# Table weights decoded as one fp32 sum, split into two fp16 parts in the last four attention steps

### What is the reference?

```python
def _L1_ffn_ref(x, lut, gate_idx, up_idx, down_idx):
    def _ghost_linear(x, idx, lut):
        w = lut[idx]
        return jnp.einsum('bsh,oh->bso', x, w)
    gate = _ghost_linear(x, gate_idx, lut)
    up = _ghost_linear(x, up_idx, lut)
    h = jax.nn.silu(gate) * up
    return _ghost_linear(h, down_idx, lut)
...
    scores = jnp.einsum('bhid,bhjd->bhij', q, k) + _alibi_mask(s, NUM_HEADS)[None]
    attn = jax.nn.softmax(scores, axis=-1)
    ctx = jnp.einsum('bhij,bhjd->bhid', attn, v)
```

### Which lines change?

Before, each step decodes two fp16 one-hots, one with the high and one with the low part of the table entry, and adds them to two fp16 sums. After, each step makes one fp32 one-hot and adds it to one fp32 sum, which takes the same space. In the last four steps (entry 15, one chunk each), the add writes the finished chunk into the one-hot's buffer, ScalarE copies it as fp16 into the high part, and VectorE subtracts that to get the low part; both parts lie over the space of the sum's chunk, one behind the other. The chunks are cut at columns 1072, 2192 and 3264, so that no weight tile lies across a cut.

```diff
-DCHUNK = IDXW // 4
+DCUTS = (0, 1072, 2192, 3264, IDXW)
+DCHUNK = max(b - a for a, b in zip(DCUTS, DCUTS[1:]))
...
-    wdec_hi = decoded("wdec_hi", [P, IDXW], F16)
-    wdec_lo = decoded("wdec_lo", [P, IDXW], F16)
+    wdec = decoded("wdec", [P, 2 * IDXW], F16)
+    wsum = layout(DEC)("wsum", [P, IDXW], F32)
...
-    onehot = st1("onehot", [P, 2, DCHUNK], F16)
+    onehot = st1("onehot", [P, DCHUNK], F32)
...
 (ScalarE, at the end of its step)
+                if isinstance(m, int) and m == LUTN - 1:
+                    a, w = 2 * DCUTS[r], DCUTS[r + 1] - DCUTS[r]
+                    act.wait_ge(s_dec, 2 * n - 2 + r)
+                    act.activation(wdec[:, a:a + w], onehot[:, 0:w], ACT.Copy).then_inc(s_wdhi, 1)
...
 (VectorE, before the steps)
-            v.tensor_copy(lut16[:], lutb[:, 0, :]).then_inc(s_lut, 1)
-            v.wait_ge(s_lut, 18)
-            v.tensor_copy(lutb[:, 1, :], lut16[:]).then_inc(s_lut, 1)
-            v.wait_ge(s_lut, 19)
-            v.tensor_tensor(lutb[:, 2, :], lutb[:, 0, :], lutb[:, 1, :], ALU.subtract).then_inc(s_lut, 1)
-            v.wait_ge(s_lut, 20)
...
             def decode_hot(n, m, r):
-                if isinstance(m, int) and m == FIRST:
+                w = DCUTS[r + 1] - DCUTS[r]
+                first = isinstance(m, int) and m == FIRST
+                if first:
                     v.wait_ge(s_idx, 17)
                 else:
-                    v.wait_ge(s_dec, 4 * n - 8)
-                for part in range(2):
-                    out = onehot[:, part, :] if not (isinstance(m, int) and m == FIRST) else weights(part, r)
-                    v.tensor_scalar(out, idx16[:, r * DCHUNK:(r + 1) * DCHUNK],
-                                    entry[:, ds(m, 1)], lutb[:, 1 + part, ds(m, 1)], ALU.is_equal, ALU.mult
+                    v.wait_ge(s_dec, decoded_before(n, m, r))
+                out = wsum[:, DCUTS[r]:DCUTS[r + 1]] if first else onehot[:, 0:w]
+                v.tensor_scalar(out, idx16[:, DCUTS[r]:DCUTS[r + 1]], entry[:, ds(m, 1)], lutb[:, 0, ds(m, 1)],
+                                ALU.is_equal, ALU.mult).then_inc(s_dec, 1)
+
+            def decode_add(n, m, r):
+                if isinstance(m, int) and m == FIRST:
+                    return
+                w = DCUTS[r + 1] - DCUTS[r]
+                v.wait_ge(s_dec, decoded_before(n, m, r) + 1)
+                total = wsum[:, DCUTS[r]:DCUTS[r + 1]]
+                out = onehot[:, 0:w] if isinstance(m, int) and m == LUTN - 1 else total
+                v.tensor_tensor(out, total, onehot[:, 0:w], ALU.add).then_inc(s_dec, 1)
+
+            def decode_low(n, m, r):
+                if isinstance(m, int) and m == LUTN - 1:
+                    a, w = 2 * DCUTS[r], DCUTS[r + 1] - DCUTS[r]
+                    v.wait_ge(s_wdhi, r + 1)
+                    v.tensor_tensor(wdec[:, a + w:a + 2 * w], onehot[:, 0:w], wdec[:, a:a + w], ALU.subtract
                                     ).then_inc(s_dec, 1)
-
-            def decode_add(n, m, part, r):
-                if not (isinstance(m, int) and m == FIRST):
-                    w = weights(part, r)
-                    v.wait_ge(s_dec, 4 * n - 8 + 2)
-                    v.tensor_tensor(w, w, onehot[:, part, :], ALU.add).then_inc(s_dec, 1)
...
                 if not last:
-                    decode_add(n, m, 0, r)
+                    decode_add(n, m, r)
                 if values is not None:
                     v.wait_ge(s_vhi, n + 12)
...
                 if not last:
-                    decode_add(n, m, 1, r)
+                    decode_low(n, m, r)
```

More of the change, by code:

```diff
@@ L145, in build @@
     entry = new("entry", [P, LUTN], F32)
-    lutb = new("lutb", [P, 3, LUTN], F32)
-    lut16 = new("lut16", [P, LUTN], F16)
+    lutb = new("lutb", [P, 1, LUTN], F32)
     BIG = region(128 * 1024)
@@ L593, in build @@
     s_ent = [k.sem(f"ent{l}_in") for l in range(LE)]
-    s_dec = k.sem("decoded")
+    s_dec, s_wdhi = k.sem("decoded"), k.sem("decoded_hi")
     s_rows, s_bcol, s_dist, s_gob = (k.sem(n) for n in ("outb_in", "bias_cols", "dist", "gate_bias"))
@@ L775, in _, with step @@
             act.activation(idx16[:], idx32[:], ACT.Copy).then_inc(s_idx, 1)
-            def step(n, r, next_of, out_h, values, last, **_):
+            def step(n, r, m, next_of, out_h, values, last, **_):
                 if out_h is not None:
@@ L837, in _, with decoded_before @@
             v.wait_ge(s_lut, 17)
-            v.tensor_copy(lut16[:], lutb[:, 0, :]).then_inc(s_lut, 1)
-            v.wait_ge(s_lut, 18)
-            v.tensor_copy(lutb[:, 1, :], lut16[:]).then_inc(s_lut, 1)
-            v.wait_ge(s_lut, 19)
-            v.tensor_tensor(lutb[:, 2, :], lutb[:, 0, :], lutb[:, 1, :], ALU.subtract).then_inc(s_lut, 1)
-            v.wait_ge(s_lut, 20)
-            def weights(part, r):
-                return (wdec_hi, wdec_lo)[part][:, r * DCHUNK:(r + 1) * DCHUNK]
+            def decoded_before(n, m, r):
+                return 2 * n - 4 + (r if isinstance(m, int) and m == LUTN - 1 else 0)
@@ L1727, in build, with dec @@
     GW = KT * INTER
-    def dec(w, which, c, o):
+    def dec(which, c, o):
         if which < 2:
-            a = which * GW + c * INTER + o * P
-            return w[:, a:a + (P if o < IC - 1 else LASTI)]
-        return w[0:(P if c < IC - 1 else LASTI), 2 * GW + c * D:2 * GW + (c + 1) * D]
+            a, n, w = which * GW + c * INTER + o * P, P, (P if o < IC - 1 else LASTI)
+        else:
+            a, n, w = 2 * GW + c * D, (P if c < IC - 1 else LASTI), D
+        r = max(i for i in range(4) if DCUTS[i] <= a)
+        assert a + w <= DCUTS[r + 1]
+        a += DCUTS[r]
+        return tuple(wdec[0:n, a + part * (DCUTS[r + 1] - DCUTS[r]):a + part * (DCUTS[r + 1] - DCUTS[r]) + w]
+                     for part in range(2))
     with nc.Block() as block:
@@ L1844, in gate_up @@
                         split3(pe, bank[2 * which + oc % 2][0:w, :],
-                               [((dec(wdec_hi, which, c, oc), dec(wdec_lo, which, c, oc)),
+                               [(dec(which, c, oc),
                                  (hT_hi[:, c, ds(b * S, S)], hT_lo[:, c, ds(b * S, S)])) for c in range(KT)]
@@ L1858, in down @@
                             pairs.append(((mT_hi[0:w, oc, ds(tok, P)], mT_lo[0:w, oc, ds(tok, P)]),
-                                          (dec(wdec_hi, 2, oc, 0), dec(wdec_lo, 2, oc, 0))))
+                                          dec(2, oc, 0)))
                         ins = split3(pe, bank[6 + q][:, (t % 2) * D:(t % 2 + 1) * D], pairs)
```

### What does the profiler show before the change?

One profiled execution on the slowest core, in us unless ns is written; L12 is line 12 of the kernel. 1 busy time (PEld: TensorE's weight loads), 2 busy tenths in 40 slices (PEclk: granted clock), 3 DMA queues, 4 the chain that ended last, 5 costly groups with the idle time before them and its releaser, 6 DMA issues. The chain is left out here.

```text
span 1084.4 us, 21889 instructions
## 1 busy us (share of the span) xinstructions
PE 949.2 (88%) x5601; PEld 548.4 (51%) x5601; DVE 812.1 (75%) x1849; ACT 594.1 (55%) x1326; POOL 703.1 (65%) x812
## 2 busy tenths in 40 slices
PE   4678999998999989999999894878997688979998
PEld 4444555554555545555555452535664354544555
DVE  5866888878888878888788783899688973675222
ACT  3357677756777757777567672344455353424221
POOL 3537788888888888888888785398344522465221
PEclk9789999999999999999989997889799698989999
DMA  7634443343333333333325643301000000000000
GB/s 296 226 138 69 74 73 73 75 73 52 73 73 73 73 68 73 73 73 73 76 50 90 151 81 49 136 1 48 16 0 0 1 1 1 0 1 21 20 19 39
DMA packets 178624, 70.51 MB, mean 65 GB/s; under 512 B 173169, under 2 KB 173457, under 8 KB 177298
## 3 DMA queue, kind: packets, MB, share of 16 engines
q1 hardware_dynamic: 178578, 69.96, 28.3%
HBM read 25.87 MB, written 2.11 MB: 26 GB/s over the span
## 5 line engine op out<-in xcount | busy, mean ns | idle before, releaser
L731 POOL TENSOR_TENSOR parts<-prob,parts 128x512 f16<-128x512 f32 (+3 forms) x256 | 225.8, 902 | 16.5 <-ACT parts L788 9.1
L725 POOL TENSOR_SCALAR prob<-prob,sinv 128x512 f32<-128x512 f32 (+3 forms) x256 | 171.9, 672 | 86.5 <-DVE sinv L887 66.6
L795 ACT ACTIVATE prob<-prob,smin 128x512 f32<-128x512 f32 (+3 forms) x256 | 140.5, 550 | 89.2 <-DVE smin L878 89.2
L788 ACT ACTIVATE parts<-prob 128x512 f16<-128x512 f32 (+3 forms) x256 | 119.5, 467 | 84.8 <-POOL prob L725 80.1
L878 DVE CUSTOM_DVE_ANT_0 prob<-bank,alibi 128x512 f32<-128x512 f32 (+3 forms) x256 | 117.2, 489 | 24.2 <-PE bank L97 13.7
L965 PE MATMUL bank<-turned,v_hi 128*128 128x128 f16 (+3 forms) x512 | 103.3, 302 | 13.3 <-DMA turned<-parts 13.2
L97 PE MATMUL bank<-hT_hi,wqk_hi 128*128 (+1 forms) x256 | 98.8, 386 | 13.1 <-DVE smin L878 11.5
L97 PE MATMUL bank<-hT_lo,wqk_hi 128*128 (+1 forms) x256 | 99.0, 387 | 0.0
L97 PE MATMUL bank<-hT_hi,wqk_lo 128*128 (+1 forms) x256 | 99.0, 387 | 0.0
L97 PE MATMUL bank<-k_hi,q_hi 128*128 128x512 f16 (+3 forms) x256 | 74.3, 303 | 21.8 <-DVE k_lo L830 16.4
L857 DVE TENSOR_SCALAR onehot<-idx,entry,lutb 128x1072 f16<-128x1072 f16 x120 | 83.2, 734 | 2.5 <-issue 2.2
(11 more groups left out here) (245 smaller groups left out, 2517.4 us busy)
## 6 DMA issues: line engine op xcount, KB each, us to landing
stage<-in_wqk SPq DMA_DIRECT2D x4, 1024.0 KB, 7.6
turned<-parts SPq DMA_TRANSPOSE x256, 2.8
idx<-in_idx SPq DMA_DIRECT2D x1, 2144.0 KB, 8.0
x<-in_x SPq DMA_DIRECT2D x1, 2048.0 KB, 8.9
stage<-in_wv SPq DMA_DIRECT2D x2, 1024.0 KB, 12.8
stage<-in_wo SPq DMA_DIRECT2D x2, 1024.0 KB, 11.6
gate<-gate_rows SPq DMA_DIRECT2D x4, 512.0 KB, 4.7
entwT<-in_entwT SPq DMA_DIRECT2D x2, 1024.0 KB, 6.9
```

What stands on the lines that cost most here:

```text
L725: g.tensor_scalar(part, part, sinv[:, t:t + 1], PS, ALU.mult, ALU.mult).then_inc(s_norm, 1)
L731: g.tensor_tensor(prob_part(1, t), prob[:, SOFF[t]:SOFF[t] + (t + 1) * P], prob_part(0, t), ALU.subtract).then_inc(s_plo0, 1)
L788: act.activation(prob_part(0, t), prob[:, SOFF[t]:SOFF[t] + (t + 1) * P], ACT.Copy).then_inc(s_phi0, 1)
L795: act.activation(part, part, ACT.Exp, bias=smin[:, t:t + 1], scale=-1.0, accum_out=ssum[:, t:t + 1]).then_inc(s_exp, 1)
```

### How long did it take before?

| what | value |
|---|---|
| median time | 1089.0 us |
| PE busy | 949.2 us (88%) |
| DVE busy | 812.1 us (75%) |
| POOL busy | 703.1 us (65%) |
| ACT busy | 594.1 us (55%) |
| busy from 400 to 500 us | PE 96.35, DVE 88.67, POOL 82.09, ACT 71.71 us |
| granted clock from 400 to 500 us | 1.00 |
| L857, one-hots of the decode, 120 | 83.2 us, 734 ns each |
| L866, low adds of the decode, 60 | 66.7 us, 1112 ns each |

### What was expected?

The step's chain through k_lo, not PE's work, was taken to bound the kernel. 1089 us plus 22 for the steps and 4 for the last four gave 1115, less a few for POOL: 1111 us, range 1083 to 1127.

### Faster or slower?

The edit cost 3.0% of the run time.

The changed kernel took 1120.05 us (median of 4 runs, 1118.59 to 1121.51), the kernel before 1087.63 us beside it (4 runs, 1084.24 to 1089.52): a ratio of 1.0302, with a 95% interval of 1.0269 to 1.0335. The change makes the kernel slower by some 32 us.

The account below looks back on a forecast made before the run.

Parts of the forecast that it names:

- The chain that was named: Attention steps: one loop through masks, exponentials, POOL, ACT, DVE up to k_lo and PE's scores sets the time, not PE's work.
- what the steps lose: 60 attention steps with an add: 0.55 us more less 0.10 each, 27 us, less a sixth, is 22 us.
- the last four steps: Last four attention steps: ScalarE copy and waiting DVE subtraction hold back the masks, about 1 us each, 4 in all.
- The length of that add: DVE ahead of v_lo and k_lo: fp32 add of 1072 columns about 1.28 us, replacing a 0.73 us high add.
- What was saved: DVE in attention steps: shorter one-hots only lengthen the wait for q_hi; the low add's absence gives 0.1 us a step.
- the way to a faster kernel that the prediction named: Attention steps: masks freed more often, POOL normalises sooner, 0.55 us hidden; 1070 us. Faster had a chance of 0.19.
- the deductions: Attention steps: 0.1 us a step off for the missing low add, then a sixth off where k_lo isn't waited for.
- The gain that was hoped for from POOL: POOL in the attention steps: gains when DVE works less, a few us off the forecast of 1115 us.
- the new layout of the weights costs the matmuls nothing: PE's later matmuls: the weights' new layout adds no time.

### Why was the prediction right, and two terms too small?

The prediction gave 1111 us, with a range of 1083 to 1127 us, and slower as the likely side. The kernel took 1120.05 us, 3.0% longer than before (2.7 to 3.4%), so a loss of 32 us where the forecast amounts to 22. The chain that was named is the one that sets the time. Two terms of its sum were too small: what the steps lose (22 us, measured 31.0 us from q_lo 4 to 61) and the last four steps (4 us, measured 9.1 us). The range was wide: it also held the time of the kernel before.

**The main cause: the fp32 add stands ahead of k_lo, on a chain that already decided the step.** In an attention step DVE makes q_lo, then the decode's add, then v_lo and k_lo (q_lo and k_lo are the fp16 low parts of the next head's q and k), and PE waits for k_lo to begin the scores, in the changed kernel 35 times in the some 36 steps from 200 to 550 us. The fp16 high add at that place took 0.71 us in the mean, the fp32 add of as many columns 1.34 us. That is 0.63 us a step, and the median of the steps from the 5th to the 52nd, the middle steps, went from 8.94 to 9.52 us, by 0.58 us. The time from q_lo's start to k_lo's grew from 1.89 to 2.54 us in the median; the rest of the loop, over the masks, the exponentials, the normalisation and q_hi to the next q_lo, kept its medians to 0.01 us in each stretch. With the fp32 add moved behind k_lo, in 56 of its 60 steps and nothing else changed, the middle step fell to 8.84 us and the kernel took 1086.18 us against 1086.02 us for the kernel before. There the last steps still lost 7.7 us, which the shorter middle steps (3.7 us) and a shorter rest (4.9 us) made up for. The other way round, with both fp16 adds of the old kernel put ahead of k_lo, so that no work was added and none became fp32, it took 1116.31 us, nearly the whole loss. And with the add at its place but the second half of its columns left out, so that it was 0.79 us long, the middle step was 8.95 us, and the kernel took 1090.35 us.

The length of that add is nearly as the prediction had it. From an fp32 add of 1024 columns (1.224 us) it took 1.28 us for 1072 columns; the measured mean is 1.34 us. The page "VectorE: DVE Perf Modes" of the Trainium skill, section "The perf-mode tier table", has a tensor_tensor in SBUF at 2x in bf16 and at 1x in fp32. The same page's formula for an fp32 tensor_tensor add, (N+151)/0.96 (section "The TRN2 errata — SBUF-src ops pay a fixed extra latency per instruction"), makes an estimate of 1.27 us for 1072 columns. This case's traces agree with the direction and nearly with the size: 0.71 us in fp16, 1.34 us in fp32.

**What was saved was worth next to nothing, nearly as forecast.** DVE lost 48.7 us of work. The one-hots (1.43 us for two, 0.88 us for one on 1072 columns) end before ScalarE delivers q_hi, so the wait behind them grew from 0.38 to 0.84 us a step (14.4 us in 38 waits, 30.3 us in 36). The low add stood behind k_lo, beside PE's scores: the first mask began 1.99 us behind k_lo's start in both kernels in the median, and 2.42 us before and 2.38 us after in the mean. That 0.04 us is what its absence gave a step, where the prediction allowed 0.1 us, and it answers the way to a faster kernel that the prediction named, by which the masks would be free so often that 0.55 us is hidden.

**The term that was mis-sized in every step: the deductions.** From 60 times 0.45 us the prediction took a sixth off, for steps in which PE didn't wait for k_lo; the 0.45 us were 0.55 us for the add, measured 0.63 us, less the 0.1 us above. Once k_lo comes later, nearly every step waits (35 waits from 200 to 550 us, 32 before, and 30.5 us in all against 11.5 us): the 48 middle steps lost 25.5 us, 0.53 us each, the longer steps at the ends of batches included, and the nine behind them 5.5 us.

**The term that was mis-sized: the last four steps.** The prediction put 1 us on each, 4 in all, for the ScalarE copy and the DVE subtraction. From the start of q_lo 61 to the start of the stage's last matmul the kernel took 49.6 us against 40.5 us, 9.1 us more. More time in adds ahead of k_lo explains hardly any of it: with both fp16 adds there the same stretch took 40.1 us. The prediction took the length of one instruction, the low add (1.12 us); what holds the masks is a wait and an instruction in a row. In the step looked at, the subtraction waited 1.72 us for ScalarE's copy, which stands behind the step's last two probability parts and takes 1.1 us itself, and then took 1.62 us; the first mask came 4.00 us behind k_lo's start, where a middle step has 1.99 us. It came 3.95 to 4.00 us behind in all three of the last four steps that make a k_lo. With the subtraction moved into the next step, behind the reciprocals, that stretch took 43.9 us, 5.7 us less, in single traces; the whole time was 1.0272 times that of the kernel before (1.0222 to 1.0323), too near 1.0302 to tell apart.

**The gain that was hoped for from POOL didn't come.** The prediction took a few us off because DVE would leave POOL more room. POOL's busy time rose instead, from 703.1 to 724.8 us: its normalisation of 128 columns, which runs beside DVE's add, went from 816 to 1260 ns and that of 384 columns from 691 to 961 ns (means from 100 to 640 us), while its low part of 128 columns, which had run beside the low add, went from 822 to 427 ns. None of it holds up a middle step: the first normalisation of a step, of 512 columns, is the one on the way to q_hi, and it took 699 and 695 ns; between 100 and 640 us the masks waited for POOL three times, 4.5 us in all. That the normalisation of 128 columns doesn't need an fp32 add beside it to be that long was seen with both fp16 adds ahead of k_lo, where it took 1293 ns.

**What came back later wasn't foreseen.** The attention steps up to the stage's last matmul lost 40.5 us in the traces, and what follows took 5.7 us less. That brought the whole nearer to the forecast, by luck as far as the prediction goes. In the stretch from 80 to 100 us behind the start of the last attention matmul PE's granted clock and matmuls were these, before and after (start and end, length, busy us of PE, PEld, DVE, ACT, POOL with counts, granted clock, DMA share, GB/s):

```profile
754.00:774.00 20.00, 18.30 (x83) 10.35 (x84) 10.98 (x38) 8.32 (x16) 6.82 (x9) 0.57 0.24 86
```

```profile
794.00:814.00 20.00, 20.00 (x135) 11.84 (x134) 15.40 (x51) 8.92 (x18) 8.22 (x11) 0.86 0.25 86
```

Before, the clock was for most of this stretch at the lower of its two levels (1.2 GHz), just as a dense run of matmuls began, and 83 were started; after, mostly at the higher (2.4 GHz), and 135 were. In the 20 us ahead it was the other way round, 1.00 before and 0.80 after. The 5.7 us lie mostly here: the matmuls from the 300th to the 360th behind the attention took 14.2 us before and 7.9 us after. That the new layout of the weights costs the matmuls nothing, as the prediction had it, fits: no time was lost behind the attention, and PE was busy for 949.1 us against 949.2 us. What shifts the dip was not isolated, and it can't be put down to the change. What follows the attention took 410.6 us in the trace of the kernel before and 404.1 to 408.7 us in those of all four kernels of the experiments; 408.7 us is that of the old kernel with its low add moved, whose code behind the attention is that of the kernel before. The kernel before alone spread from 1079.50 to 1089.53 us over 19 runs.

### What carries over to other kernels?

An engine's work is priced by its place on the chain of the step, not by its sum: halving the number of decode instructions took 48.7 us from DVE and cost 32 us, because one of the remaining ones grew by 0.63 us ahead of the operand that PE waits for. Before merging two instructions into a wider one, look at what each stands in front of; the same fp32 add behind k_lo, longer there by half a microsecond, was mostly hidden beside PE's scores, and the middle step came out 0.1 us shorter than before the change. For an operation that waits for another engine and then holds the queue, add the wait to its length.

### What did the runs show of the hardware?

An add of DVE on two SBUF operands and work of POOL lengthen each other, by the place of the add and not only by its size. The fp16 add of 1072 columns took 0.71 us ahead of v_lo and 1.19 us behind k_lo, where POOL makes its low parts:

```profile
L866 DVE TENSOR_TENSOR wdec_hi<-wdec_hi,onehot 128x1072 f16<-128x1072 f16 x38 | 27.0, 710 | 0.0
L866 DVE TENSOR_TENSOR wdec_lo<-wdec_lo,onehot 128x1072 f16<-128x1072 f16 x37 | 43.9, 1186 | 0.0
```

With the second one moved ahead of v_lo, right behind the first, it took 0.72 us. The fp32 add took 1.34 us and 1.82 us at the two places (means on 1072 columns):

```profile
L864 DVE TENSOR_TENSOR wsum<-wsum,onehot 128x1072 f32<-128x1072 f32 x18 | 24.2, 1342 | 0.0
```

```profile
L864 DVE TENSOR_TENSOR wsum<-wsum,onehot 128x1072 f32<-128x1072 f32 x19 | 34.6, 1823 | 0.0
```

The first two rows are the kernel before, then come the changed kernel and the one with the add behind k_lo, all from 200 to 550 us. POOL's normalisation of 128 columns, which stands beside the add ahead of v_lo, took 387 ns with no add there, 732 ns beside the add at half width and 1260 ns beside the whole fp32 add, and its low part of 128 columns took 1283 ns beside the fp32 add behind k_lo and 427 ns in the changed kernel, with no add there (means from 100 to 640 us). Two of these rows, with the add behind k_lo:

```profile
L725 POOL TENSOR_SCALAR prob<-prob,sinv 128x128 f32<-128x128 f32 x59 | 22.8, 387 | 5.6
L731 POOL TENSOR_TENSOR parts<-prob,parts 128x128 f16<-128x128 f32 x59 | 75.7, 1283 | 0.0
```

The page "SBUF — State Buffer" of the Trainium skill, section "SBUF: two separate sides", describes a port pair shared by GpSimd and VectorE as an exclusive lock held for a whole instruction, also for a VectorE operation with two SBUF inputs against a GpSimd operation that reads SBUF. The traces agree in kind: POOL's 128-column normalisation went from 816 to 1260 ns beside the longer add, and DVE's add grew by half a microsecond beside POOL's subtractions. That the port is what makes either of them longer is not shown by a run here.
